# Four edits around the first feed-forward: conversions moved between engines, two down steps in f16 halves, a fold issued in pieces, a few more filler matmuls

## The chip, the cores and the metric

One Trainium2 chip, the same program on all 8 of its cores. Each core computes its own 256 of the 2048 tokens (two tiles of 128) and loads all weights itself; the cores do not talk to each other. The metric is the device time in microseconds of the slowest core, median of the runs.

## The reference

Two layers, each a cross attention and a feed-forward over experts, with a residual around each; x is 4 x 512 x 128.

```python
# layer 0
x = x + attention0(layernorm(x), ctx, ctx, mask)      # 16 heads of 8, softmax over 32 keys
xf = layernorm(x)
scores = sigmoid(xf @ gate_weight.T)                  # 32 experts, top 6 out of the top 4 groups
for e in range(32):                                   # weight c[e] is 0 where e is not picked
    routed += c[e] * ((silu(xf @ gate[e].T) * (xf @ up[e].T)) @ down[e].T)
x = x + routed + shared_expert(xf)
# layer 1
lat, ctxn = layernorm(layernorm(x)), layernorm(ctx)   # with weights and biases
attn = softmax(clip((lat @ Wq) @ (ctxn @ Wk).T * 64 ** -0.5, -11, 11))   # 16 heads of 64, 32 keys
x = x + (attn @ (ctxn @ Wv)) @ Wo + bo
xf = layernorm(x)
x = x + sum_e cw[:, e] * ((silu(xf @ w1[e]) * (xf @ w3[e])) @ w2[e])     # 4 usable experts, top 2
```

## The kernel before

It is written for the five engines by hand: each engine (TensorE, VectorE, ScalarE, GpSimd, SyncE; PE, DVE, ACT, POOL, SP in the profile) has one function in which its instructions stand in the order of issue, and semaphores tie them together. Every operand stays in SBUF. No planner reorders anything, so what stands ahead of a waiting instruction on its engine decides who waits behind it.

**The feed-forwards.** All experts of a layer are computed for all tokens, as one wide matrix cut into slots of 128 hidden rows: 17 slots in layer 0, 22 in layer 1. Two slots make a step: steps 0 to 8 belong to layer 0, steps 9 to 19 to layer 1. Of each step n, `gate(n)` and `up(n)` are matmuls of 128 by 256 columns per slot, ACT applies the silu to the gate (`gate_silu(n)`), DVE multiplies silu, up and routing weight into `hid` (`weighted_silu(n)`, `hidden(n)`), and `down(n)` adds the step to `acc_ps`. A product of f32 numbers is built of f16 halves: a weight w is scaled by 64 and split into `hi = f16(64 w)` and `lo = f16(64 w - hi)`, and three f16 matmuls per slot (hi by hi, lo by hi, hi by lo) take the place of one f32 matmul. Steps in `FLOAT_STEPS` (line 55) run their down product in plain f32 instead: all nine steps of layer 0 and step 19. An f32 matmul shows as two records in the trace.

**The splits.** The raw weights come in chunks (`CHUNKS`, line 74), named here (layer, matrix, chunk) with matrix 0 = gate, 1 = up, 2 = down. `split_high` makes the hi half on ACT. `split_low` makes the lo half: on DVE in one instruction that reads the raw and the hi half (line 318), on POOL in two, `scale_weights` (line 330, raw times 64 in place) and `less_high` (line 337, minus hi). `LO_ENGINE` says which engine has which chunk, and `lo_wait` makes PE wait for the chunk of a slot before the first matmul of that slot. PE's order in layer 0 is gate 0 to 5, up 0, gate 6, up 1, gate 7 (with the transposes of the routing weights, line 606, inside), gate 8, and then up and down in turn. The tail is `down(4)`, `down(5)`, `down(7)`, `down(8)`, `down(6)`. `gate(5)` writes the PSUM bank that `gate(2)` used, so it waits for `gate_silu(2)`. `up(0)` and `up(1)` need chunk (0,1,0).

**The root.** A layernorm takes its 1/sqrt on POOL, as a power of -0.5 on 128x2 numbers (`inverse_sigma`, line 1271), between DVE's `var_eps` (line 925) and DVE's `xn` (line 929). f0 is the norm ahead of the first feed-forward; while its root runs, DVE makes the lo half of (0,0,2).

**The fold.** In layer 1 the value projection and Wo are multiplied ahead of time: 8 matmuls of 128 by 64 stationary columns (line 676) and one for the bias row (line 679) into `up_ps`, copied to `fold_v` by ACT (line 868). They stand behind the four score matmuls (line 669). Behind them come x1 added to the result's banks (line 704, `rows_before`), the transposes of the probabilities (line 693, `turn1`) and the products with `fold_v` (line 686, `values1`). `x2_bank[1]` is the same bank as the fold's, so `rows_before(1)` waits until ACT has copied the fold.

**Fillers.** `warm(n)` (line 399) multiplies zeros into a bank that nobody reads, in places where PE waits. `acc_ps` is free for it between the uses.

Of the kernel before, what the change touches and what calls it, by code (L numbers as in the profile page):

```python
# [92 lines left out]
def build_program():  # L93
# [15 lines left out]
    with ExitStack() as stack:  # L109
# [285 lines left out]
        def _(pe):  # L395
# [276 lines left out]
            pe.wait_ge(kv_done, 4)  # L672
            pe.wait_ge(ld_wo1, 16)
            for k in range(8):
                rows, c = slice(64 * (k % 2), 64 * (k % 2) + 64), k // 2
                mm = pe.matmul(up_ps[rows, 0, c * P:(c + 1) * P], v1_pair[:, k, :, :].rearrange("p h j -> p (h j)"), wo1[:, k, :],
                               start=True, stop=(k > 0))
                if k == 0:
                    pe.matmul(up_ps[0:2 * KEYS, 0, 0:P], ones_row[:, P - KEYS:P + KEYS], rows_sb[:, P:2 * P], start=False, stop=True)
            mm.then_inc(fold_v_mm, 1)  # L680
# [724 lines left out]
```

## Time and profile before

| what | value |
|---|---|
| median of 3 runs | 89.52 us (89.5, 89.52, 90.1) |
| the profiled execution | 89.96 us |
| its slowest core, core 6: first to last instruction | 88.4 us |
| spans of the eight cores | 86.6 to 88.4 us |
| busy on core 6, share of the span | PE 90%, DVE 67%, POOL 62%, ACT 57% |
| chain that ended last, by engine | PE 69%, DVE 9%, issue 9%, DMA 4%, POOL 3%, ACT 2% |

The profiled execution took 1.56 us more than its longest span. The times below are microseconds from the span's start on the core named; a row of the timeline gives the start, the time from the first instruction's start to the last one's end, and in brackets how long the engine had been idle before, and who released it.

### The profile page before, as it was taken

How to read it: one execution, taken by the hardware profiler on the slowest of the kernel's cores; microseconds unless marked ns; L12 is line 12 of the kernel's file. 1: busy time of each engine (PE TensorE's matmuls, PEld its weight loads, DVE VectorE, ACT ScalarE, POOL GpSimd, SP SyncE). 2: the span in 40 equal slices, each digit the busy share in tenths (PEclk: the TensorE clock that was granted, in tenths of full speed). 3: DMA queues.
4: the chain of work that ended last, by engine and by line, in shares of the span. 5: the costliest groups of instructions: out<-in, count | busy, mean ns of one | idle time of the engine just before them, and what ended most of it. 6: DMA issues, size and time to landing. Idle time of an engine off the chain costs nothing.

```text
span 88.4 us, 2395 instructions; the slowest of 8 cores (86.6 to 88.4 us)
## 1 busy us (share of the span) xinstructions
PE 79.7 (90%) x652; PEld 59.6 (67%) x652; DVE 59.0 (67%) x178; ACT 50.6 (57%) x108; POOL 54.9 (62%) x64
## 2 busy tenths in 40 slices
PE   2989996789697999999999799997999999999980
PEld 1268883641485888788789367933868877778950
DVE  2077759985766579989916568855658869975510
ACT  0614934585479899600038465797778595855400
POOL 6031555995999999599003017049999686799910
PEclk9999999999999999999999999999999999999999
DMA  0799999999997100099089100000000000000001
GB/s 0 198 265 212 333 315 250 345 337 336 339 347 293 67 0 0 0 301 359 4 250 357 46 0 0 7 0 0 0 0 4 7 4 0 0 0 7 0 0 59
DMA packets 3102, 11.14 MB, mean 126 GB/s; under 512 B 489, under 2 KB 1042, under 8 KB 2578
## 3 DMA queue, kind: packets, MB, share of 16 engines
q1 hardware_dynamic: 2944, 10.84, 37.6%
q10 hardware_dynamic: 146, 0.16, 1.0%
q8 instruction: 6, 0.10, 0.4%
q14 instruction: 6, 0.05, 0.2%
HBM read 10.86 MB, written 0.13 MB: 124 GB/s over the span
## 4 chain that ended last, share of the span: by engine, by line
PE 69%; DVE 9%; issue 9%; DMA 4%; POOL 3%; ACT 2%; DVEq 0%; ACTq 0%; POOLq 0%
PE acc_ps L587 10%; PE up_ps L560 6%; PE up_ps L562 5%; PE up_ps L561 5%; DMA keys_sb<-keys 4%; PE gate_ps L532 3%; PE acc_ps L595 3%; PE acc_ps L597 2%; PE acc_ps L596 2%; PE gate_ps L533 2%; PE gate_ps L536 2%; PE acc_ps L399 2%; POOL rstd_f L1271 2%; PE m_ps L574 2%; PE m_ps L428 2%
## 5 line engine op out<-in xcount | busy, mean ns | idle before, releaser
L330 POOL TENSOR_TENSOR w_raw<-w_raw,weight_scale 128x512 f32<-128x512 f32 (+1 forms) x13 | 15.0, 1156 | 0.9 <-ACT w1hi L757 0.9
L1319 POOL TENSOR_TENSOR hid_lo<-wkv_sb,hid_hi 128x512 f16<-128x512 f32 x10 | 12.0, 1226 | 2.3 <-ACT hid_hi L819 2.3
L1150 DVE SCALAR_TENSOR_TENSOR wkv_sb<-up_ps,silu 128x512 f32<-128x512 f32 (+1 forms) x12 | 7.9, 664 | 3.4 <-PE up_ps L562 3.1
L587 PE MATMUL acc_ps<-wkv_sb,w_raw 128*128 128x256 f32 x38 | 9.4, 384 | 0.0
L399 PE MATMUL acc_ps<-zeros 128*128 128x512 f16 (+1 forms) x29 | 9.3, 446 | 0.0
L819 ACT ACTIVATE hid_hi<-wkv_sb 128x512 f16<-128x512 f32 x10 | 6.3, 627 | 5.0 <-DVE wkv_sb L1150 5.0
L337 POOL TENSOR_TENSOR w0lo<-w_raw,w0hi 128x512 f16<-128x512 f32 (+1 forms) x7 | 8.6, 1225 | 0.9
L337 POOL TENSOR_TENSOR w1lo<-w_raw,w1hi 128x640 f16<-128x640 f32 (+1 forms) x6 | 8.2, 1361 | 0.9
L757 ACT ACTIVATE w1hi<-w_raw 128x512 f16<-128x512 f32 (+1 forms) x15 | 8.7, 646 | 0.0
L587 PEld LDWEIGHTS acc_ps<-wkv_sb,w_raw 128*128 128x128 f32 x38 | 6.7, 190 | 1.1 <-issue 0.3
L318 DVE SCALAR_TENSOR_TENSOR w1lo<-w_raw,w1hi 128x512 f16<-128x512 f32 x9 | 7.1, 802 | 0.2 <-issue 0.2
L811 ACT ACTIVATE silu<-gate_ps 128x512 f32<-128x512 f32 (+1 forms) x11 | 6.2, 575 | 0.7 <-PE gate_ps L536 0.6
L761 ACT ACT_TABLE_LOAD x4 | 5.1, 1283 | 2.2 <-POOL k_pair L1280 2.1
L560 PE MATMUL up_ps<-xchi,w1hi 128*128 128x256 f16 (+1 forms) x24 | 6.1, 277 | 0.2
L562 PE MATMUL up_ps<-xchi,w1lo 128*128 128x256 f16 (+1 forms) x24 | 6.0, 273 | 0.0
L561 PE MATMUL up_ps<-xclo,w1hi 128*128 128x256 f16 (+1 forms) x24 | 6.0, 272 | 0.0
L855 ACT ACTIVATE y_t<-acc_ps 128x128 f32<-128x128 f32 x2 | 0.4, 274 | 8.8 <-PE acc_ps L587 8.8
L596 PE MATMUL acc_ps<-hid_lo,w1hi 128*128 128x256 f16 x20 | 5.5, 273 | 0.0
L597 PE MATMUL acc_ps<-hid_hi,w1lo 128*128 128x256 f16 x20 | 5.5, 273 | 0.0
L595 PE MATMUL acc_ps<-hid_hi,w1hi 128*128 128x256 f16 x20 | 5.5, 272 | 0.0
L399 PEld LDWEIGHTS acc_ps<-zeros 128*128 128x128 f16 x29 | 3.3, 118 | 2.9 <-issue 1.3
L757 ACT ACTIVATE w0hi<-w_raw 128x512 f16<-128x512 f32 (+1 forms) x8 | 5.0, 668 | 0.0
(288 smaller groups left out, 222.1 us busy)
## 6 DMA issues: line engine op xcount, KB each, us to landing
w_raw<-w_gate SPq DMA_DIRECT2D x1, 1408.0 KB, 18.7
w_raw<-w_up SPq DMA_DIRECT2D x1, 1408.0 KB, 8.4
w_raw<-w_down SPq DMA_DIRECT2D x1, 1408.0 KB, 7.0
wkv_sb<-wkv SPq DMA_DIRECT2D x1, 1024.0 KB, 10.0
w_raw<-w_gate SPq DMA_DIRECT2D x3, 256.0 KB, 5.8
w_raw<-w_up SPq DMA_DIRECT2D x1, 576.0 KB, 11.7
w_raw<-w_down SPq DMA_DIRECT2D x1, 576.0 KB, 14.4
w_raw<-w_up SPq DMA_DIRECT2D x2, 256.0 KB, 11.3
```

What stands on the lines that cost most here:

```text
L330: engine.tensor_tensor(raw[:, cols], raw[:, cols], weight_scale[:, :].broadcast_to((P, cols.stop - cols.start)), ALU.mult).then_inc(scaled, 1)
L337: engine.tensor_tensor(lo[:, which, cols], raw[which][:, cols], hi[:, which, cols], ALU.subtract).then_inc(done[layer][which], 1)
L399: pe.matmul(bank, zeros[:, 0:P], zeros[:, 0:bank.shape[-1]], start=True, stop=True)
L560: pe.matmul(bank, hi[:, 1, cols], x_hi, start=True, stop=False)
L561: pe.matmul(bank, hi[:, 1, cols], x_lo, start=False, stop=False)
L562: mm = pe.matmul(bank, lo[:, 1, cols], x_hi, start=False, stop=True)
L587: mm = pe.matmul(acc_ps[:, 0:TOK], WEIGHTS[layer][0][2][:, s * P:(s + 1) * P], hid[:, n % RING, i * TOK:(i + 1) * TOK], start=(s == 0), st ...
L595: pe.matmul(acc_ps[:, 0:TOK], hi[:, 2, cols], hid_hi[:, r, tok], start=(s == 0), stop=False)
L596: pe.matmul(acc_ps[:, 0:TOK], hi[:, 2, cols], hid_lo[:, r, tok], start=False, stop=False)
L757: act.activation(hi[:, which, cols], raw[which][:, cols], ACT.Copy, scale=SW).then_inc(whi_done[layer][which], 1)
L1150: done = dve.scalar_tensor_tensor(hid[:, r, 0:w], factor, COMB * (SW if n in FLOAT_STEPS else 1.0), silu[:, step_of(n)[1], 0:w], op0=ALU.m ...
L1319: pool.tensor_tensor(hid_lo[:, n % RING, :], hid[:, n % RING, :], hid_hi[:, n % RING, :], ALU.subtract).then_inc(lo_done, 1)
```

## The change

1. **Chunk (0,1,3)'s hi half** moves on ACT from behind `gate_silu(1)` to behind `gate_silu(4)`.
2. **The gate's lo halves of layer 0.** (0,0,2) goes from DVE, where it stood beside the root of f0, to POOL, behind the root. (0,0,0) is scaled by ACT, between the first two exponentials, so POOL only subtracts. All that POOL does up to the root, (0,0,0) and (0,0,1), is complete ahead of it.
3. **Down steps 4 and 5** leave `FLOAT_STEPS` and run in f16 halves. Their weights are the new chunk (0,2,0). ACT makes its hi half and scales it, POOL subtracts; ACT and POOL also split `hid` of the two steps (`hidden_high`, `hidden_low`). ACT's hi halves of (1,0,3) and (1,0,4) come after `hidden_high(5)`, and ACT also scales these two chunks, which POOL did.
4. **The fold** goes to `acc_ps` in three pieces: pairs 0 and 1 ahead of the transposes of layer 1's norm, in place of two fillers; bias row and pairs 2 and 3 behind them, in place of one filler; pairs 4 to 7 behind the scores. `rows_before(1)` no longer waits for the copy, and `values1(0)` stands ahead of `turn1(2)`.
5. **Two smaller ones.** One filler of 256 columns ahead of the query matmuls (line 438), and five instead of three ahead of the first attention's `values(0)` (line 468). The lo half of (1,1,0) goes from DVE to POOL.

```diff
-FLOAT_STEPS = tuple(range(STEPS0)) + (STEPS - 1,)
+FLOAT_STEPS = (0, 1, 2, 3, 6, 7, 8, STEPS - 1)
...
-CHUNKS = [[[(0, 4), (4, 8), (8, 12), (12, 17)], [(0, 4), (4, 8), (8, 12), (12, 17)], []],
+CHUNKS = [[[(0, 4), (4, 8), (8, 12), (12, 17)], [(0, 4), (4, 8), (8, 12), (12, 17)], [(8, 12)]],
...
-        LO_ENGINE = [["PPDP", "PPPP", ""], ["DDDPP", "DDDPP", "PPDDD"]]
+        LO_ENGINE = [["PPPP", "PPPP", "P"], ["DDDPP", "PDDPP", "PPDDD"]]
...
             turn_rows("q0", q_turn_bank)
             spread_keys(1)
+            warm(1, acc_ps[:, 0:TOK])
...
-            warm(3)
+            warm(5)
...
             mm.then_inc(fold_k_mm, 1)
-            warm(2)
+            def values_fold(pairs):
+                for k in pairs:
+                    rows, c = slice(64 * (k % 2), 64 * (k % 2) + 64), k // 2
+                    mm = pe.matmul(acc_ps[rows, c * P:(c + 1) * P], v1_pair[:, k, :, :].rearrange("p h j -> p (h j)"), wo1[:, k, :],
+                                   start=True, stop=(k > 0))
+                return mm
+            pe.wait_ge(y_done, TILES)
+            pe.wait_ge(kv_done, 4)
+            pe.wait_ge(ld_wo1, 16)
+            values_fold((0, 1))
             turn_rows("l1", lat_bank)
-            warm(1)
+            pe.matmul(acc_ps[0:2 * KEYS, 0:P], ones_row[:, P - KEYS:P + KEYS], rows_sb[:, P:2 * P], start=False, stop=True)
+            values_fold((2, 3))
             pe.wait_ge(fold_k_done, 1)
...
+            values_fold(range(4, 8)).then_inc(fold_v_mm, 1)
...
-                else:
-                    pe.wait_ge(fold_v_done, 1)
...
             rows_before(0)
+            rows_before(1)
             turn1(0)
             turn1(1)
-            rows_before(1)
+            values1(0)
             turn1(2)
-            values1(0)
             turn1(3)
...
             exponentials(0)
+            first_cols = chunk_cols(0, 0, 0)
+            act.wait_ge(whi_done[0][0], 1)
+            act.activation(w0_raw[0][:, first_cols], w0_raw[0][:, first_cols], ACT.Copy, scale=SW).then_inc(scaled_act, 1)
...
-            after_silu = {0: [(0, 1, 2)], 1: [(0, 1, 3)]}
+            after_silu = {0: [(0, 1, 2)], 4: [(0, 1, 3)]}
...
-            after_hidden = {2: [(1, 0, 0)], 3: [(1, 0, 1), (1, 0, 2)], 4: [(1, 0, 3)], 5: [(1, 0, 4)]}
+            after_hidden = {1: [(0, 2, 0)], 2: [(1, 0, 0)], 3: [(1, 0, 1), (1, 0, 2)], 5: [(1, 0, 3), (1, 0, 4)]}
...
+                if n == 1:
+                    scale_raw(0, 2, 0)
+            scale_raw(1, 0, 3)
+            scale_raw(1, 0, 4)
...
-            rows_and_norm("f0", out_mm, xa_bank, lambda: split_low(dve, 0, 0, 2, wlo_dve))
+            rows_and_norm("f0", out_mm, xa_bank, lambda: None)
...
-            split_low(dve, 1, 1, 0, wlo_dve)
...
-            split_low(pool, 0, 0, 0, wlo_pool)
-            scale_weights(pool, 0, 0, 1)
+            pool.wait_ge(scaled_act, 1)
+            less_high(pool, 0, 0, 0, wlo_pool)
+            split_low(pool, 0, 0, 1, wlo_pool)
             inverse_sigma("f0")
-            less_high(pool, 0, 0, 1, wlo_pool)
+            split_low(pool, 0, 0, 2, wlo_pool)
...
-            split_low(pool, 1, 0, 3, wlo_pool)
-            split_low(pool, 1, 0, 4, wlo_pool)
+            pool.wait_ge(scaled_act, 2)
+            less_high(pool, 0, 2, 0, wlo_pool)
+            for n in range(STEPS0):
+                hidden_low(n)
+            for c in (3, 4):
+                pool.wait_ge(scaled_act, c)
+                less_high(pool, 1, 0, c, wlo_pool)
             inverse_sigma("l1")
+            split_low(pool, 1, 1, 0, wlo_pool)
```

On POOL, from the lo half of the gate's first chunk to that of the up's first chunk, (0,1,0), the last row; `w0lo` is a lo half, `w_raw` a scaling, `rstd_f` the root of f0. Before:

```order
L330 TENSOR_TENSOR w_raw<-w_raw,weight_scale 128x512
L337 TENSOR_TENSOR w0lo<-w_raw,w0hi 128x512
L330 TENSOR_TENSOR w_raw<-w_raw,weight_scale 128x512
L1271 TENSOR_TENSOR rstd_f<-var_eps_f,minus_half 128x2
L337 TENSOR_TENSOR w0lo<-w_raw,w0hi 128x512
L330 TENSOR_TENSOR w_raw<-w_raw,weight_scale 128x640
L337 TENSOR_TENSOR w0lo<-w_raw,w0hi 128x640
L330 TENSOR_TENSOR w_raw<-w_raw,weight_scale 128x512
L337 TENSOR_TENSOR w0lo<-w_raw,w0hi 128x512
```

And after the change:

```order
L338 TENSOR_TENSOR w0lo<-w_raw,w0hi 128x512
L330 TENSOR_TENSOR w_raw<-w_raw,weight_scale 128x512
L338 TENSOR_TENSOR w0lo<-w_raw,w0hi 128x512
L1289 TENSOR_TENSOR rstd_f<-var_eps_f,minus_half 128x2
L330 TENSOR_TENSOR w_raw<-w_raw,weight_scale 128x512
L338 TENSOR_TENSOR w0lo<-w_raw,w0hi 128x512
L330 TENSOR_TENSOR w_raw<-w_raw,weight_scale 128x640
L338 TENSOR_TENSOR w0lo<-w_raw,w0hi 128x640
L330 TENSOR_TENSOR w_raw<-w_raw,weight_scale 128x512
L338 TENSOR_TENSOR w0lo<-w_raw,w0hi 128x512
```

Between the root and the lo half of (0,1,0) stand five instructions before and six after: one subtraction of 512 columns has gone ahead of the root, and a scaling and a subtraction, those of (0,0,2), have come in behind it.

On PE, from the folded keys (line 660) to the first sum with x1; `wo_sb,v_pair` are the pieces of the fold, `zeros` the fillers, `fold_k,o_t` the scores. Before:

```order
L660 MATMUL m_ps<-k_pair,wq_sb 128x64 x8
L399 MATMUL acc_ps<-zeros 128x512 x2
L428 MATMUL m_ps<-late_sb,xn_l 128x128
L428 MATMUL up_ps<-late_sb,xn_l 128x128
L399 MATMUL acc_ps<-zeros 128x512
L669 MATMUL gate_ps<-fold_k,o_t 128x256 x2
L669 MATMUL m_ps<-fold_k,o_t 128x256
L669 MATMUL up_ps<-fold_k,o_t 128x256
L676 MATMUL up_ps<-wo_sb,v_pair 64x128
L679 MATMUL up_ps<-rows_sb,ones_row 64x128
L676 MATMUL up_ps<-wo_sb,v_pair 64x128 x7
L704 MATMUL m_ps<-x,late_sb 128x128
```

After:

```order
L662 MATMUL m_ps<-k_pair,wq_sb 128x64 x8
L670 MATMUL acc_ps<-wo_sb,v_pair 64x128 x2
L429 MATMUL m_ps<-late_sb,xn_l 128x128
L429 MATMUL up_ps<-late_sb,xn_l 128x128
L679 MATMUL acc_ps<-rows_sb,ones_row 64x128
L670 MATMUL acc_ps<-wo_sb,v_pair 64x128 x2
L684 MATMUL gate_ps<-fold_k,o_t 128x256 x2
L684 MATMUL m_ps<-fold_k,o_t 128x256
L684 MATMUL up_ps<-fold_k,o_t 128x256
L670 MATMUL acc_ps<-wo_sb,v_pair 64x128 x4
L710 MATMUL m_ps<-x,late_sb 128x128
```

The scores now have the bias row and two pairs of the fold between them and the transposes, and only four pairs behind them.

On ACT, from the second silu of layer 0 to the copies of the key pairs. Before:

```order
L811 ACTIVATE silu<-up_ps 128x512
L757 ACTIVATE w0hi<-w_raw 128x640
L811 ACTIVATE silu<-gate_ps 128x512 x2
L811 ACTIVATE silu<-m_ps 128x512
L811 ACTIVATE silu<-gate_ps 128x512
L834 ACTIVATE k_pair<-acc_ps 64x8x32 x2
```

After:

```order
L821 ACTIVATE silu<-up_ps 128x512
L821 ACTIVATE silu<-gate_ps 128x512 x2
L821 ACTIVATE silu<-m_ps 128x512
L763 ACTIVATE w0hi<-w_raw 128x640
L821 ACTIVATE silu<-gate_ps 128x512
L844 ACTIVATE k_pair<-acc_ps 64x8x32 x2
```

The conversion has moved behind three more silus; the silu of `gate(2)` is the first of the two in `gate_ps`.

## Rows read from the trace of the kernel before

**Rows 1.** The cores: span and mean granted clock of PE, the fastest and slowest.

```profile
core 5: 86.6 us, clock 1.000
core 6: 88.4 us, clock 1.000
```

**Rows 2.** Core 0 by stretches: busy, clock and DMA as the first line says.

```profile
core 0: us, PE busy (x) PEld busy (x) DVE busy (x) ACT busy (x) POOL busy (x), PEclk, DMA share, GB/s
8.00:11.00 3.00, 3.00 (x14) 2.70 (x15) 1.83 (x6) 2.45 (x7) 2.00 (x5) 0.50 1.00 305
```

**Rows 3.** Timeline of PE on core 6, the two filler places: start, length, instructions, idle before.

```profile
9.42 1.06 PE L399 MATMUL acc_ps<-zeros 128*128 128x256 f16 x4
...
15.76 0.30 PE L468 MATMUL up_ps<-probs_t,vblock 128*32 128x32 f32 x13 [0.97 <-DVE probs_t L1000]
```

**Rows 4.** Timeline of POOL on core 6: the roots and the lo halves.

```profile
20.89 1.06 POOL L1271 TENSOR_TENSOR rstd_f<-var_eps_f,minus_half 128x2 f32<-128x2 f32 x1 [0.97 <-DVE var_eps_f L925]
21.92 1.14 POOL L337 TENSOR_TENSOR w0lo<-w_raw,w0hi 128x512 f16<-128x512 f32 x1
23.04 1.24 POOL L330 TENSOR_TENSOR w_raw<-w_raw,weight_scale 128x640 f32<-128x640 f32 x1
...
25.78 1.04 POOL L330 TENSOR_TENSOR w_raw<-w_raw,weight_scale 128x512 f32<-128x512 f32 x1
26.96 1.16 POOL L337 TENSOR_TENSOR w0lo<-w_raw,w0hi 128x512 f16<-128x512 f32 x1
...
47.92 0.69 POOL L1271 TENSOR_TENSOR rstd_l<-var_eps_l,minus_half 128x2 f32<-128x2 f32 x1 [6.00 <-DVE var_eps_l L925]
```

**Rows 5.** Timeline of DVE on core 6.

```profile
20.69 0.69 DVE L318 SCALAR_TENSOR_TENSOR w0lo<-w_raw,w0hi 128x512 f16<-128x512 f32 x1
22.05 0.73 DVE L929 TENSOR_SCALAR xn_f<-gate_ps,mv_f,rstd_f 128x128 f32<-128x128 f32 x2 [0.68 <-POOL rstd_f L1271]
...
37.94 0.68 DVE L1147 TENSOR_TENSOR wkv_sb<-m_ps,xchi 128x512 f32<-128x512 f32 x1
...
41.09 1.37 DVE L318 SCALAR_TENSOR_TENSOR w1lo<-w_raw,w1hi 128x512 f16<-128x512 f32 x1
```

**Rows 6.** Timeline of ACT on core 6, around the silu of step 2.

```profile
26.54 0.74 ACT L757 ACTIVATE w0hi<-w_raw 128x640 f16<-128x640 f32 x1
27.16 1.08 ACT L811 ACTIVATE silu<-gate_ps 128x512 f32<-128x512 f32 x2
```

**Rows 7.** Timeline of PE on core 6, first feed-forward.

```profile
28.01 0.27 PE L532 MATMUL gate_ps<-xhi,w0hi 128*128 128x256 f16 x1 [0.50 <-ACT silu L811]
...
28.66 0.27 PE L560 MATMUL up_ps<-xhi,w0hi 128*128 128x256 f16 x1
...
41.41 4.20 PE L587 MATMUL acc_ps<-wkv_sb,w_raw 128*128 128x256 f32 x18
45.45 0.38 PE L651 MATMUL m_ps<-xa,late_sb 128*128 128x128 f32 x2
```

**Rows 8.** Timeline of PE on core 6, scores and fold.

```profile
49.59 0.30 PE L428 MATMUL up_ps<-late_sb,xn_l 128*128 128x128 f32 x1
...
50.27 1.10 PE L669 MATMUL gate_ps<-fold_k,o_t 128*128 128x256 f32 x4 [0.16 <-ACT o_t L862]
...
52.53 0.43 PE L679 MATMUL up_ps<-rows_sb,ones_row 1*64 1x128 f32 x2
52.89 1.09 PE L676 MATMUL up_ps<-wo_sb,v_pair 128*64 128x128 f32 x14
53.91 0.49 PE L704 MATMUL m_ps<-x,late_sb 128*128 128x128 f32 x2
```

**Rows 9.** Timeline of DVE and PE on core 6, last transpose of the probabilities.

```profile
55.00 0.42 DVE L1201 TENSOR_TENSOR probs<-probs,row_inv 128x256 f32<-128x256 f32 x1
...
55.42 0.67 PE L686 MATMUL m_ps<-fold_v,probs_t 128*128 128x128 f32 x4
55.93 0.38 PE L693 MATMUL gate_ps<-late_sb,probs 128*128 128x128 f32 x2
```

More of the change, by code:

```diff
@@ L249, in build_program @@
         whi_done = [[sem(f"whi{y}_{k}") for k in range(3)] for y in (0, 1)]
-        LO_ENGINE = [["PPDP", "PPPP", ""], ["DDDPP", "DDDPP", "PPDDD"]]
+        LO_ENGINE = [["PPPP", "PPPP", "P"], ["DDDPP", "PDDPP", "PPDDD"]]
         wlo_dve, wlo_pool = ([[sem(f"wlo_{e}{y}_{k}") if e in LO_ENGINE[y][k] else None for k in range(3)] for y in (0, 1)] for e in "DP")
-        scaled = sem("scaled")
+        scaled, scaled_act = sem("scaled"), sem("scaled_act")
         ghi_done, glo_done = sem("ghi_done"), sem("glo_done")
@@ L335, in less_high @@
             cols = chunk_cols(layer, which, c)
-            engine.wait_ge(scaled, scaled_count[0])
+            if scaled_count[0]:
+                engine.wait_ge(scaled, scaled_count[0])
             engine.tensor_tensor(lo[:, which, cols], raw[which][:, cols], hi[:, which, cols], ALU.subtract).then_inc(done[layer][which], 1)
@@ L670, in _ @@
                           start=True, stop=True).then_inc(score1_mm, 1)
[L672 to L680, printed above, removed]
+            values_fold(range(4, 8)).then_inc(fold_v_mm, 1)
             def values1(u):
@@ L843, in _, with scale_raw @@
             gate_silu(STEPS0 - 2)
-            after_hidden = {2: [(1, 0, 0)], 3: [(1, 0, 1), (1, 0, 2)], 4: [(1, 0, 3)], 5: [(1, 0, 4)]}
+            after_hidden = {1: [(0, 2, 0)], 2: [(1, 0, 0)], 3: [(1, 0, 1), (1, 0, 2)], 5: [(1, 0, 3), (1, 0, 4)]}
+            def scale_raw(layer, which, c):
+                raw, cols = WEIGHTS[layer][0][which], chunk_cols(layer, which, c)
+                act.wait_ge(whi_done[layer][which], c + 1)
+                act.activation(raw[:, cols], raw[:, cols], ACT.Copy, scale=SW).then_inc(scaled_act, 1)
             for n in range(STEPS0):
@@ L865, in _ @@
                 act.activation(probs1[:, u // 2, unit_cols(u)], score1_bank[u], ACT.Exp, scale=SCALE1).then_inc(exp1_done, 1)
-                if u == UNITS - 1:
-                    act.wait_ge(fold_v_mm, 1)
-                    act.activation(fold_v[:, :, :], up_ps[:, 0, :].rearrange("p (c d) -> p c d", c=4), ACT.Copy).then_inc(fold_v_done, 1)
+            act.wait_ge(fold_v_mm, 1)
+            act.activation(fold_v[:, :, :], acc_ps[:, :].rearrange("p (c d) -> p c d", c=4), ACT.Copy).then_inc(fold_v_done, 1)
             for u in range(UNITS):
```

## The prediction

> **What bounds the kernel now.** I read the cores first, then the chain that ended last by engine, then the timeline of PE with its idle times, and at each idle time the timeline of the engine named as the releaser. The chain is PE for 69% of the span, so an edit counts only where it moves the start of a PE stretch or shortens one. The reader is to see three things. The spans differ by 1.8 us between cores that run the same program [rows 1], and the difference arises ahead of the first attention: in core 0 PE ran at a granted clock of 0.50, the 1.2 GHz level, from 8 to 11 us [rows 2], and on core 6 the fillers of 256 columns at 9.42 take 0.21 us each [rows 3], which is the lower level too (256 columns in f16 take 0.11 us at 28.01 [rows 7]). Second, from 23.8 to 45.5 us PE is nearly gapless, with one stop of note: `gate(5)` at 28.01, after 0.50 us of waiting for a silu [rows 7]. Third, around the layernorms PE waits for a chain of small DVE and POOL instructions.
>
> **The root of f0.** POOL's power takes 1.06 us for 128x2 numbers at 20.89, while the same instruction for l1 takes 0.69 [rows 4]. The difference in the rows is the neighbour: DVE's split of (0,0,2) runs from 20.69 to 21.38 [rows 5] on top of the first. With it gone I take 0.69, so the normalised rows, and PE's first gate, start 0.37 earlier. Bounds: 0 if the neighbour is not the cause, 0.37 if it is.
>
> **The silu.** ACT's conversion of (0,1,3) starts at 26.54, and the silu of step 2 follows at 27.16 [rows 6], just ahead of the stop at 28.01. Behind the fifth silu it no longer stands there. PE finished issuing gate 4 at about 27.35, so `gate(5)` would start there, less 0.37 for the root: 26.98 in place of 28.01, finished issuing at 27.63. POOL needs that hi half only some 5 us later. So far PE is 1.03 us ahead.
>
> **What is late next: the up chunk on POOL.** `up(0)` needs the lo half of (0,1,0), the instruction at 26.96, done at 28.12; before, PE came for it at 28.66 [rows 4, 7], so 0.54 of slack. Between the root and that instruction POOL now has a scaling and a subtraction for (0,0,2) more and one subtraction less. From the rows: a subtraction of 512 costs 1.12 from start to start (21.92 to 23.04), the 640 pair 2.74 (23.04 to 25.78), a 512 pair 1.18 + 1.16 = 2.34 to its end. After: root starts at 20.89, next instruction 0.66 later at 21.55, the new pair until 23.84 (2.29, from start to start), the 640 pair until 26.58, the (0,1,0) pair done at 28.92. With 0.13 until PE's first matmul, `up(0)` starts at 29.05: 0.39 later than before, after a wait of 1.4 us. Everything gained up to there is lost and 0.39 more, since PE is in order and from `up(0)` to the end of the step has no idle time in which to make it up. Term: +0.39. Bounds: -1.0 (POOL is not late at all) to +0.76 (the root stays at 1.06). The later up chunks do not decide: (0,1,1) would be done at 31.2, and PE comes for it at 32.3.
>
> **Down steps 4 and 5.** Nine slots in f32 take 41.41 to 45.45, 0.449 per slot [rows 7]. A slot in f16 halves is three matmuls of 0.109 (28.01 to 28.66 is six), 0.327. Four slots: 4 x 0.122 = -0.49. The price is work elsewhere. ACT: one conversion and three scalings of 0.6 to 0.7 and two `hidden_high`, beside 8 us in which it had nothing to do. POOL: the subtraction of (0,2,0), until about 37.4, two `hidden_low` of 1.16 (as the subtraction at 26.96 [rows 4]) and the two of (1,0,3) and (1,0,4), whose scalings it has lost. `hid(5)` is written by DVE at 37.94 + 0.68 [rows 5], with the shift 39.0; ACT's hi half by 39.7, POOL's two lo halves by 40.4 and 41.5. PE comes for `down(4)` at 41.80 and for `down(5)` at 42.45: 1 us of slack. Term: -0.49; bounds -0.49 and 0 (the tail waits for something else, below). SP issues the load of the next up matrix 0.8 later, as POOL's (0,1,3) is later; its reader comes after 46, and it had landed at 44.
>
> **The fold.** Taken out of the stretch behind the scores are half of the pairs, the bias row and the wait of `rows_before(1)`, and `turn1(3)`, which waited behind `values1(0)`, now goes first. DVE's last product ends at 55.42 and PE took its transposes at 55.93 [rows 9]; 0.13 is what such a handover takes, so -0.38. From there PE has the same gapless 1.5 us to do. But the front of it grows. Before, a filler stood between the second transpose at 49.59 and the scores at 50.27 [rows 8]. Now: transpose issued 49.70, change of tile shape 0.10, the bias row 0.36 (52.53 to 52.89), two pairs 0.24 (2 of 7 in the 0.82 from 52.89 to where the change back begins), and the change back 0.20 (53.91 less about 53.71): the scores start at 50.60. Term: +0.33 on everything behind the scores, since exp, clip, sums and inverses follow them as a chain. Pairs 0 and 1 ahead of the transposes take some 0.6 in a stretch where PE waited 0.30 after two fillers of 0.43; hidden. Net of the fold: -0.05; bounds -0.38 (bias row and pairs fit into the gap) to +0.25 (PE is still late for the last transpose). The lo half of (1,1,0) lies on POOL between 48.6 and 50.9, where it had nothing to do until 52.8: nothing.
>
> By the Trainium skill (TensorEngine Tiling (Array Packing), Tiling Modes, Key Properties) changing the tiling mode drains TensorE. It speaks against cutting the fold: each of three pieces brings a change in and out. [...]
>
> **Fillers.** The 256 columns ahead of the query matmuls come on a path that was gapless on the slow cores, at half clock: +0.10 of the 0.21, as a wait of about 0.1 was there. Bounds 0 and 0.21. Two fillers of 512 more ahead of 15.76 fit into the 0.97 [rows 3]. On core 0 they may keep the clock up, but the slowest core decides.
>
> **The sum.** +0.10 + 0.39 - 0.49 - 0.05 = -0.05 on the profiled execution's 89.96: 89.9. That execution was 0.44 above the median of 89.52, so the forecast for the median is 89.4, rounded down a little for the cores that may gain at the start. A measurement tells about 1% here, 0.9 us; the forecast is no change.
>
> **The rivals.**
>
> *PE finds its up chunk ready.* If DVE's companion work had slowed POOL elsewhere too, or POOL's pairs run faster than in the rows, the 1.03 us won ahead of `up(0)` stays: 89.5 - 1.03 - 0.49 + 0.05 = 88.0; with half of it 88.6. For it: nothing else is wrong with the arithmetic of the gap. Against: the same POOL rows have the same lengths in all pairs of the trace. 14%.
>
> *DVE and POOL collide in the tail.* DVE's split of (1,0,0) took 1.37 at 41.09, beside a POOL instruction, against 0.69 for the same form [rows 5]. The product for `down(7)` stands behind it. Now POOL's two subtractions of (1,0,3) and (1,0,4) begin at about 41.7, where DVE's split begins at 41.5. If POOL gets in first, the product for step 7 is ready at about 43.5 instead of 42.8, while PE, made faster, comes at 43.1: the f16 steps' gain is spent on a wait, +0.45 to the sum, 89.9: still no change. 15%, and its time is in the range.
> By the Trainium skill (GPSIMD Engine Reference, Key points) GpSimd shares its SBUF interfaces with VectorE, and instructions with two SBUF inputs contend; DVE's splits are such. The 1.06 and the 1.37 agree.
>
> *The clock falls in the new gap.* This one ends on the other side. PE now idles 1.4 us ahead of `up(0)`, more than anywhere else between 16 us and the end. On core 0 the clock went to 0.50 for three microseconds after a stretch of small matmuls with pauses [rows 2]. If a core loses it at 29, three microseconds of matmuls take twice as long, +1.5 us: 91.0. It decides from the point where some core shows under 1.00 behind 28 us. Against: the 0.97 ahead of 15.76 [rows 3] and the pauses at 22 cost no core its clock. 10%.
>
> *The change as forecast*, 61%.
>
> **How the numbers follow.** Forecast 89.4. The range goes down to the half-won gap, 88.5, and up to the collision with some of the upper bounds (root 0.37), 90.2; it leaves out most of the clock rival and of the full gain. Faster by over 1%: the first rival and a tail of the forecast, 0.18. Slower by over 1%: the clock and the upper bounds together, 0.14. Within 1%: 0.68.
>
> **What would show it.** Root of f0 at 0.69; `gate(5)` without an ACT wait; `up(0)` with a POOL wait of 1.2 to 1.5 us, at 0.3 to 0.5 later than before; the stretch from there to line 651 shorter by 0.5; scores 0.3 later after the second transpose, the last `turn1` 0.1 behind DVE's product. Wrong would be: no POOL wait ahead of `up(0)`, a wait ahead of the first f16 down matmul, or a PE clock under 1.00 after 28 us.

## The result

| | before | changed |
|---|---|---|
| median, us | 89.63 (89.50 to 90.10, 4 executions) | 91.17 (90.48 to 91.19, 4 executions) |
| ratio, 95% interval | | 1.0144 (1.0083 to 1.0205) |
| mean span of a core, us | 87.59 (144 spans) | 88.70 (32 spans) |

The changed kernel is slower by 1.4%. The forecast was 89.4 with a range up to 90.2: the time moved the other way, and past the end of the range. The 144 spans of the kernel before are from 18 executions of a later session, with a median of 89.6. In some experiments many executions had cores at a granted clock near 0.87; there I give no whole time, or only the ratio to the kernel before in the same session, and read stages on a core that was granted 1.00 throughout, unless I say otherwise.

One measure carries most of what follows: the distance from the start of DVE's `var_eps` of f0 to a later row of the same core. It leaves out the start, where cores differ by up to 2 us. On cores at full clock it repeats within 0.03 us, in the same execution and in others, with two exceptions: core 1 of e10, where it is 0.97 longer (PE stood idle for 0.80 at one matmul of the gate, and the trace names nothing that it waited for), and core 3 of e15, where it is 0.15 shorter. For the changed kernel, core 3:

```profile
core 3: 89.7 us, clock 1.000
```
```profile
20.75 0.17 DVE L944 TENSOR_SCALAR var_eps_f<-mv_f 128x2 f32<-128x2 f32 x1
...
87.14 0.42 DVE L1282 SCALAR_TENSOR_TENSOR y_t<-acc_ps,x_cols 128x256 f32<-128x256 f32 x1 [2.29 <-PE acc_ps L599]
```

That is 66.39. The kernel before, core 6, has 85.88 - 20.57 = 65.31:

```profile
20.57 0.17 DVE L925 TENSOR_SCALAR var_eps_f<-mv_f 128x2 f32<-128x2 f32 x1
...
85.88 0.42 DVE L1264 SCALAR_TENSOR_TENSOR y_t<-acc_ps,x_cols 128x256 f32<-128x256 f32 x1 [2.29 <-PE acc_ps L597]
```

The difference, 1.08, is what the mean core lost (88.70 - 87.59 = 1.11). The other 0.4 of the 1.54 between the medians is not placed: f0 starts only 0.18 later in the slowest profiled core (20.75 against 20.57). A part of it may be the clock, see under rival 3.

**The root and the first up step.** POOL's timeline, changed kernel, answers to [rows 4]:

```profile
21.07 0.71 POOL L1289 TENSOR_TENSOR rstd_f<-var_eps_f,minus_half 128x2 f32<-128x2 f32 x1 [0.89 <-DVE var_eps_f L944]
21.75 1.03 POOL L330 TENSOR_TENSOR w_raw<-w_raw,weight_scale 128x512 f32<-128x512 f32 x1
...
25.44 1.40 POOL L338 TENSOR_TENSOR w0lo<-w_raw,w0hi 128x640 f16<-128x640 f32 x1
26.80 1.04 POOL L330 TENSOR_TENSOR w_raw<-w_raw,weight_scale 128x512 f32<-128x512 f32 x1
28.33 1.15 POOL L338 TENSOR_TENSOR w0lo<-w_raw,w0hi 128x512 f16<-128x512 f32 x1 [0.49 <-POOL w_raw L330]
```

The root is back at 0.71. But between the scaling of (0,1,0), which ends at 27.84, and its subtraction POOL stands idle for 0.49 us, where such a handover takes 0.14 in the pairs above it. The name in the bracket is that of POOL's own scaling, which was done: the trace shows no other engine that held it. All eight cores show 0.48 or 0.49. PE's timeline, answers to [rows 7]:

```profile
27.18 0.27 PE L534 MATMUL gate_ps<-xhi,w0hi 128*128 128x256 f16 x1
...
29.63 0.27 PE L562 MATMUL up_ps<-xhi,w0hi 128*128 128x256 f16 x1 [1.63 <-POOL w0lo L338]
...
42.37 0.27 PE L597 MATMUL acc_ps<-hid_hi,w0hi 128*128 128x256 f16 x1
...
43.68 2.32 PE L589 MATMUL acc_ps<-wkv_sb,w_raw 128*128 128x256 f32 x10
45.84 0.39 PE L653 MATMUL m_ps<-xa,late_sb 128*128 128x128 f32 x2
```

`gate(5)` waits for nothing, `up(0)` for 1.63 us. The tail goes from 42.37 to 45.84, 3.47 where it was 4.04.

**The fold.** PE's timeline, answers to [rows 8, 9]; the third row is the bias row, and the scores follow the second transpose by 0.96, where it was 0.68:

```profile
49.98 0.30 PE L429 MATMUL up_ps<-late_sb,xn_l 128*128 128x128 f32 x1
50.21 0.43 PE L679 MATMUL acc_ps<-rows_sb,ones_row 1*64 1x128 f32 x2
50.57 0.44 PE L670 MATMUL acc_ps<-wo_sb,v_pair 128*64 128x128 f32 x4
50.94 0.92 PE L684 MATMUL gate_ps<-fold_k,o_t 128*128 128x256 f32 x3
...
55.27 0.41 PE L701 MATMUL m_ps<-late_sb,probs 128*128 128x128 f32 x2 [0.61 <-POOL probs L1355]
55.66 0.68 PE L694 MATMUL m_ps<-fold_v,probs_t 128*128 128x128 f32 x4
56.18 0.60 PE L701 MATMUL gate_ps<-late_sb,probs 128*128 128x128 f32 x4
```

Values (L694) come ahead of turns 2 and 3, which stand together in the last row.

**Layer 1, where I had forecast nothing.** DVE of the kernel before on core 6, rows that did not stand ahead of the prediction, then POOL beside it:

```profile
65.32 0.28 DVE L1232 COPY comb_t<-m_ps 8x256 f16<-8x256 f16 x1 [0.69 <-PE m_ps L606]
65.78 0.72 DVE L318 SCALAR_TENSOR_TENSOR w1lo<-w_raw,w1hi 128x512 f16<-128x512 f32 x1 [0.18 <-issue]
66.42 0.74 DVE L1241 TENSOR_TENSOR weighted<-m_ps,xf 128x256 f32<-128x256 f32 x2
67.44 1.60 DVE L1245 SCALAR_TENSOR_TENSOR xclo<-weighted,xchi 128x256 f16<-128x256 f32 x2 [0.28 <-ACT xchi L893]
```
```profile
67.47 1.29 POOL L330 TENSOR_TENSOR w_raw<-w_raw,weight_scale 128x512 f32<-128x512 f32 x1
```

The same in the changed kernel:

```profile
65.99 0.28 DVE L1250 COPY comb_t<-m_ps 8x256 f16<-8x256 f16 x1 [0.69 <-PE m_ps L608]
66.20 0.97 DVE L318 SCALAR_TENSOR_TENSOR w1lo<-w_raw,w1hi 128x512 f16<-128x512 f32 x1
67.42 0.76 DVE L1259 TENSOR_TENSOR weighted<-m_ps,xf 128x256 f32<-128x256 f32 x2 [0.26 <-PE m_ps L737]
68.46 2.30 DVE L1263 SCALAR_TENSOR_TENSOR xclo<-weighted,xchi 128x256 f16<-128x256 f32 x2 [0.28 <-ACT xchi L912]
```
```profile
68.15 1.03 POOL L330 TENSOR_TENSOR w_raw<-w_raw,weight_scale 128x512 f32<-128x512 f32 x1
69.32 1.16 POOL L338 TENSOR_TENSOR w1lo<-w_raw,w1hi 128x512 f16<-128x512 f32 x1
```

From the copy of `comb_t` to the first `xclo` it is 2.12 before and 2.47 now, and from there to the end 0.24 more. Read who comes first. Before, DVE's `xclo` starts at 67.44 and POOL's scaling 0.03 later: DVE's pair takes 1.60 and POOL's scaling, alone 1.03, takes 1.29. Now POOL has started at 68.15 and DVE comes at 68.46: POOL takes its 1.03, DVE's pair 2.30.

By the Trainium skill (SBUF — State Buffer, SBUF: two separate sides) the port pair that VectorE and GpSimd share is an exclusive lock between a VectorE instruction with two SBUF inputs and a GpSimd one that reads SBUF: whichever starts first has it for the whole instruction, and the other is blocked. The trace agrees: where DVE is first its two instructions take 0.42 and 1.26 and POOL's 1.29, where POOL is first they take 1.00 and 1.38 and POOL's 1.03.

The table gives the distance from `var_eps` of f0 of the two kernels and the experiments, in us, each from rows of one core at full clock, good to 0.01. `y_t` is ACT's first row of layer 0's result, and the last product is DVE's last with `row_inv`, ahead of the last transpose. e4, e11 and e12 are missing, as no profiled core of theirs kept the full clock.

| kernel | up(0) | y_t | scores | last product | last statistics of f1 | xclo pair (length) | last of DVE |
|---|---|---|---|---|---|---|---|
| before | 8.09 | 25.14 | 29.70 | 34.43 | 37.19 | 46.87 (1.60) | 65.31 |
| changed | 8.87 | 25.35 | 30.19 | 34.94 | 37.67 | 47.71 (2.30) | 66.39 |
| e1 | 7.08 | 23.55 | 28.39 | 33.15 | 35.88 | 45.57 (1.60) | 64.01 |
| e2 | 7.70 | 24.78 | 29.35 | 34.08 | 36.83 | 46.52 (1.60) | 64.96 |
| e3 | 8.85 | 25.35 | 29.92 | 34.64 | 37.40 | 47.45 (2.30) | 66.12 |
| e5, e10, e16 | 7.08 | 23.56 | 28.13 | 32.85 | 35.61 | 45.30 (1.60) | 63.74 |
| e6 | 8.52 | 25.01 | 29.86 | 34.61 | 37.35 | 47.04 (1.60) | 65.47 |
| e7 | 8.12 | 24.62 | 29.19 | 33.92 | 36.68 | 46.38 (1.61) | 64.81 |
| e8 | 8.86 | 25.34 | 30.18 | 34.93 | 37.87 | 47.90 (2.30) | 66.57 |
| e9 | 7.09 | 23.93 | 28.50 | 33.22 | 35.98 | 45.68 (1.60) | 64.12 |
| e13 | 8.53 | 25.03 | 29.87 | 34.63 | 37.36 | 47.39 (2.30) | 66.07 |
| e14 | 8.53 | 25.02 | 29.87 | 34.62 | 37.35 | 47.41 (2.28) | 66.07 |
| e15 | 8.85 | 25.34 | 30.18 | 34.93 | 37.67 | 47.36 (1.60) | 65.80 |

### The profile page after: what moved, and what is told of

Its sections match the earlier page's. It is cut to its first block, busy times and chain, and to the rows that moved or that the text cites. A ratio compares the mean times of both kernels' runs of the same rounds, so it can differ in the third digit from the quotient of the medians.

```text
span 89.7 us, 2431 instructions; the slowest of 8 cores (87.7 to 89.7 us)
## 1 busy us (share of the span) xinstructions
PE 79.9 (89%) x656; PEld 59.9 (67%) x656; DVE 59.4 (66%) x176; ACT 54.6 (61%) x115; POOL 59.2 (66%) x68
## 4 chain that ended last, share of the span: by engine, by line
PE 65%; POOL 11%; DVE 8%; issue 6%; DMA 4%; ACT 2%; ACTq 1%; DVEq 0%; POOLq 0%
PE acc_ps L589 7%; PE up_ps L562 6%; PE up_ps L563 5%; PE up_ps L564 5%; DMA rows_sb<-rows 4%; POOL w0lo L338 4%; POOL w_raw L330 4%; PE acc_ps L400 4%; PE acc_ps L597 3%; PE acc_ps L599 3%; PE acc_ps L598 3%; PE m_ps L576 2%; PE gate_ps L452 2%; ACT probs L885 2%; POOL rstd_f L1289 2%
## 5 line engine op out<-in xcount | busy, mean ns | idle before, releaser
L1338 POOL TENSOR_TENSOR hid_lo<-wkv_sb,hid_hi 128x512 f16<-128x512 f32 x12 | 14.3, 1217 | 5.0 <-ACT hid_hi L829 5.0
L330 POOL TENSOR_TENSOR w_raw<-w_raw,weight_scale 128x512 f32<-128x512 f32 (+1 forms) x12 | 13.3, 1109 | 0.0
L338 POOL TENSOR_TENSOR w0lo<-w_raw,w0hi 128x512 f16<-128x512 f32 (+1 forms) x9 | 10.9, 1212 | 1.4 <-POOL w_raw L330 0.5
L829 ACT ACTIVATE hid_hi<-wkv_sb 128x512 f16<-128x512 f32 x12 | 7.5, 629 | 6.7 <-DVE wkv_sb L1169 5.4
L338 POOL TENSOR_TENSOR w1lo<-w_raw,w1hi 128x640 f16<-128x640 f32 (+1 forms) x7 | 9.9, 1425 | 1.0 <-ACT w_raw L859 0.3
L589 PE MATMUL acc_ps<-wkv_sb,w_raw 128*128 128x256 f32 x30 | 7.6, 383 | 0.0
L562 PE MATMUL up_ps<-xhi,w0hi 128*128 128x256 f16 x17 | 4.6, 272 | 1.6 <-POOL w0lo L338 1.6
L763 ACT ACTIVATE w0hi<-w_raw 128x512 f16<-128x512 f32 (+1 forms) x9 | 5.6, 662 | 0.0
L589 PEld LDWEIGHTS acc_ps<-wkv_sb,w_raw 128*128 128x128 f32 x30 | 5.2, 190 | 0.6
```

Source lines behind the costliest of these rows:

```text
L330: engine.tensor_tensor(raw[:, cols], raw[:, cols], weight_scale[:, :].broadcast_to((P, cols.stop - cols.start)), ALU.mult).then_inc(scaled, 1)
L338: engine.tensor_tensor(lo[:, which, cols], raw[which][:, cols], hi[:, which, cols], ALU.subtract).then_inc(done[layer][which], 1)
L562: pe.matmul(bank, hi[:, 1, cols], x_hi, start=True, stop=False)
L589: mm = pe.matmul(acc_ps[:, 0:TOK], WEIGHTS[layer][0][2][:, s * P:(s + 1) * P], hid[:, n % RING, i * TOK:(i + 1) * TOK], start=(s == 0), st ...
L763: act.activation(hi[:, which, cols], raw[which][:, cols], ACT.Copy, scale=SW).then_inc(whi_done[layer][which], 1)
L1338: pool.tensor_tensor(hid_lo[:, n % RING, :], hid[:, n % RING, :], hid_hi[:, n % RING, :], ALU.subtract).then_inc(lo_done, 1)
```

## The experiments

**e1: the chunk (0,0,2) off POOL.** From the changed kernel:

```diff
-        LO_ENGINE = [["PPPP", "PPPP", "P"], ...
+        LO_ENGINE = [["PPDP", "PPPP", "P"], ...
             keep_rows(xa, xa_bank, xa_done)
+            split_low(dve, 0, 0, 2, wlo_dve)
-            split_low(pool, 0, 0, 2, wlo_pool)
```

> The changed kernel, but the lo half of gate chunk (0,0,2) is made by DVE, behind its copies of the layer-0 rows, and no longer by POOL. Theory A (POOL's queue ahead of up(0) is the largest part of the loss): POOL is relieved of 1.04 + 1.16 + two gaps = 2.3 us, so the 1.63 us wait ahead of up(0) goes to 0 or 0.2, up(0) starts about 1.5 us earlier against var_eps of f0, and the whole is 1.0 to 1.6 us faster than the changed kernel, 89.6 to 90.2. Rival B (the later PE stages wait for something else that POOL's delay only hides): the wait goes, but less than 0.5 us of it reaches the end. The idle 0.49 us of POOL inside its pair for (0,1,0): if it belongs to a count of instructions on POOL, it shows up two instructions later in the program; if to that place (a neighbour on DVE or ACT), it stays there.

The wait ahead of `up(0)` is gone, it starts 1.79 earlier, and all of it reaches the end with 0.59 more from layer 1: 64.01 against 66.39. Theory A. Against the kernel before, `up(0)` is 1.01 earlier, the 1.03 of my arithmetic for the gap. POOL's idle stretch, core 0, is now two instructions later, in the pair of (0,1,1), off the path:

```profile
24.98 1.16 POOL L338 TENSOR_TENSOR w0lo<-w_raw,w0hi 128x512 f16<-128x512 f32 x1
26.10 1.03 POOL L330 TENSOR_TENSOR w_raw<-w_raw,weight_scale 128x512 f32<-128x512 f32 x1
27.62 1.16 POOL L338 TENSOR_TENSOR w0lo<-w_raw,w0hi 128x512 f16<-128x512 f32 x1 [0.48 <-ACT w0hi L763]
```

**e12: the same, but the split beside the root,** `lambda: split_low(dve, 0, 0, 2, wlo_dve)` as in the kernel before.

> The changed kernel with DVE's split of (0,0,2) back where it stood, beside POOL's root of f0, and POOL relieved of it. Against e1 it differs in that place alone. Theory A (the split beside the root is what makes the root take 1.06): root 1.06, up(0) 0.35 to 0.4 later than e1 (7.42 to 7.5 behind var_eps of f0), the same difference at the end. Rival B: root 0.71 also here, up(0) at 7.1.

The root takes 1.06 again, and `up(0)` comes at 7.43, 0.35 later than in e1; core 0, shown here, had the full clock up to there. The neighbour is the cause of the slow root:

```profile
19.94 0.69 DVE L318 SCALAR_TENSOR_TENSOR w0lo<-w_raw,w0hi 128x512 f16<-128x512 f32 x1
```
```profile
20.14 1.06 POOL L1289 TENSOR_TENSOR rstd_f<-var_eps_f,minus_half 128x2 f32<-128x2 f32 x1 [0.85 <-DVE var_eps_f L944]
```

**e2: the silu alone.** From the kernel before:

```diff
-            after_silu = {0: [(0, 1, 2)], 1: [(0, 1, 3)]}
+            after_silu = {0: [(0, 1, 2)], 4: [(0, 1, 3)]}
```

> The kernel before with the conversion of (0,1,3) moved behind the fifth silu, and nothing else. POOL's queue is as before, its chunk for up(0) done at about 28.1, so PE gains what stood between that and its arrival: gate(5) without its 0.50 us wait, up(0) about 0.4 us earlier, the whole 0.3 to 0.5 us faster than before (89.1 to 89.3). Rival: the conversion at its new place makes ACT late for a later silu, and the whole is as before or slower.

65.31 became 64.96, ratio 0.996 (0.993 to 0.999): the wait ahead of `gate(5)` is gone, and `up(0)` is 0.39 earlier, then held by POOL's chunk.

**e7: the down steps alone.** From the kernel before: `FLOAT_STEPS`, the chunk of down, the scalings on ACT and the order of POOL's tail as in the change, nothing else.

> The kernel before with down steps 4 and 5 in f16 halves, their scaling on ACT, and nothing else of the change. Theory A: the stretch from up(0) to y_t is shorter by 0.57 as in the changed kernel (17.05 to 16.48), and so is the whole: var_eps to end 64.74. Rival B (DVE and POOL collide in the tail, as their phases are others here): a wait ahead of a down step, 0.1 to 0.5 less of a gain. No change in layer 1: DVE has as many instructions as before.

From `up(0)` to `y_t` 16.50 instead of 17.05; in all 0.50 less, ratio 0.995 (0.992 to 0.997). No wait in the tail: rival B fell.

**e3: the fold back in one piece.** The PE code of the fold, the turns and the values, and the place of ACT's copy of it, as in the kernel before.

> The changed kernel with the fold of v1 and wo1 back in one piece behind the scores, into the old bank, with the old order of the turns. Theory A (the fold in pieces costs): the scores start 0.68 instead of 0.96 us behind the second transpose, the last turn comes 0.4 behind DVE's product as before, the last values 0.2 to 0.3 us earlier against the second transpose, the whole 0.2 to 0.4 us faster than the changed kernel. Rival B (the fold gains, as the change means it to): 0.2 to 0.4 us slower.

66.12 against 66.39: the pieces cost 0.27, all of it ahead of the scores (4.57 against 4.84 from `y_t`).

**e8: the order that I had priced.**

```diff
-            values1(0)
             turn1(2)
             turn1(3)
+            values1(0)
```

> The changed kernel with all four turns ahead of the first values, the order that the forecast priced. Theory A (values(0) standing ahead of turns 2 and 3 is what ate the forecast 0.38): the last turn starts 0.13 behind DVE's last product, and the last values end earlier against it by 0.2 to 0.4 (2.73 to 2.35-2.5 from that product to the last statistics of f1). Rival B (the copies of ACT, 0.38 each and in order, bound it): the turn is early, the statistics less than 0.15 earlier.

From the last product to the last statistics it is 2.94 instead of 2.73: slower by 0.2. (The ratio to before, 1.019, 1.011 to 1.027, also holds cores whose clock fell, see under rival 3.) The early turn does not help: values(0), which then stands behind it, brings the first statistics of f1 0.39 later.

**e4: the lo half of (1,1,0) back on DVE.**

> The changed kernel with the lo half of (1,1,0) back on DVE, ahead of that of (1,1,1), and off POOL. It has one DVE instruction more ahead of the f1 norm than the changed kernel, and two POOL instructions fewer. Theory A (the 0.6 us lost between the f1 norm and the second xclo comes from where DVE's split of (1,1,2) falls against POOL's scaling, and that from an idle stretch of 0.18 us on DVE that depends on how many instructions DVE has had): the idle stretch comes back or moves by one instruction, and the xclo pair takes 1.6 or 2.3 us with it, not something between. Rival B (the lo half of (1,1,0) on POOL has an effect of its own): the pair takes 1.6 us again with no change in DVE's idle time. Whole: 90.5 to 91.2.

Ratio to before 1.012 (1.007 to 1.017), so no gain of note over the changed kernel. The profiled cores were granted 0.87, and the pair took 2.18 with an idle 0.38 ahead of the weighted rows; at another pace of PE this decides nothing. On cores granted 0.87 the same pair takes 1.72 in e2 and 2.18 in e5, which have 1.60 at full clock, and 1.83 in e3, which has 2.30: it has no two fixed lengths, but follows who starts first and by how much. e15 decides the question at full clock, with the split left on POOL.

**e5: e1 and e3 together.**

> The version of e1 (DVE splits (0,0,2) behind its copies of the rows) with the fold of e3 (in one piece, behind the scores, old order of turns). If the two effects are independent, the way from var_eps of f0 to the last instruction is 64.0 us (e1) less 0.27 (e3) = 63.74 on a core at full clock, against 65.31 in the kernel before and 66.38 in the changed one; the whole is 1.5 us faster than before, near 88.0, ratio 0.982. Rival: the fold brings a new phase of DVE against POOL in layer 1, and the xclo pair goes from 1.60 back to 2.3; then 64.3.

**e10 and e16: the same kernel again.**

> The kernel of e5 again, timed on another occasion. 63.77 us from var_eps of f0 to the end against 65.31: ratio 0.982 to 0.986, the whole near 88.1.

> The kernel of e5 a third time, to time it beside the three others: var_eps of f0 to end 63.77 us against 65.31 in the kernel before and 66.38 in the changed one; ratio to the kernel before 0.982 to 0.988.

63.74 to 63.77 in all three, core 1 of e10 apart: 64.01 less 0.27, the effects add. e5 gives no ratio, as each of its executions had cores near 0.87 and those of the kernel before beside it did not. The timing that counts is e16: 88.13 us, ratio 0.982 (0.979 to 0.985); e10 had 0.988 (0.984 to 0.992). This version beats both kernels.

**e6: seven instructions that do nothing.** From the changed kernel:

```diff
+        pad = sb("pad", [P, 16])
+            dve.memset(pad[:, 8:9], 0.0)
             dve.wait_ge(kp_done, 1)
+            for i in range(6):
+                pool.memset(pad[:, i:i + 1], 0.0)
             pool.wait_ge(vkeys_done, 2)
```

> The changed kernel with instructions added that do nothing: six memsets of one column on POOL while it waits for the keys, and one on DVE while it waits for the first key projection. Theory A (an idle stretch comes at a fixed number of instructions on each engine): POOL's idle 0.49 us moves six instructions forward, from inside the pair for (0,1,0) to just ahead of the root of f0, where POOL waits anyway, so up(0) starts 0.35 to 0.49 earlier (8.4 to 8.5 us behind var_eps of f0, not 8.87); DVE's unexplained 0.26 us ahead of the first weighted rows of layer 1 goes or moves one instruction forward, behind its split, and the xclo pair takes 1.60 instead of 2.30 us. var_eps to end: about 65.2 to 65.6 instead of 66.38. Rival B (they belong to these places): both stay, and the whole is that of the changed kernel.

89.53 us, ratio 0.997 (0.994 to 1.000), where the changed kernel has 1.014. POOL's idle stretch is gone, `up(0)` 0.35 earlier; the `xclo` pair takes 1.60; and the first attention, of which I had expected nothing, is 0.42 shorter.

**e13, e14, e15: which of them did what.** Two memsets on POOL; six on POOL; one on DVE.

> The changed kernel with two memsets of one column on POOL ahead of its wait for the keys' transposes. Theory A (POOL's idle stretch sits at a fixed count of its instructions): it moves two instructions forward, from the subtraction of (0,1,0) to the subtraction of (0,0,3), still ahead of the chunk for up(0), so up(0) stays at 8.87 behind var_eps of f0. Rival B (any added instruction removes it): 8.4 to 8.5.

> The changed kernel with the six memsets of e6 on POOL and none on DVE. Theory A: up(0) at 8.53 as in e6, the stretch from first masked scores to turned probabilities 3.84 as in the changed kernel, the idle 0.26 ahead of the weighted rows of layer 1 still there and the xclo pair at 2.30: var_eps to end 66.38 - 0.34 = 66.04, unless the phase of POOL in layer 1 moves with it.

> The changed kernel with the one memset of e6 on DVE and none on POOL. Theory A: 3.42 instead of 3.84 in the first attention; up(0) still at 8.87; no idle stretch ahead of the weighted rows of layer 1, xclo pair 1.60: var_eps to end 66.38 - 0.57 = 65.81, the whole 1.0 us faster than the changed kernel (0.42 + 0.57). Rival B: the xclo pair stays at 2.30, since it was POOL's memsets that shifted it in e6.

e14 and e15 came out as expected, within 0.03: 66.07 and 65.80. With 0.42 less in the first attention e15's ratio to the kernel before is 1.005 (1.001 to 1.008), where e13 and e14 have 1.008 and 1.010. e15, core 1, DVE and POOL, with POOL's scaling again just behind DVE:

```profile
64.89 0.28 DVE L1252 COPY comb_t<-m_ps 8x256 f16<-8x256 f16 x1 [0.69 <-PE m_ps L609]
65.09 0.97 DVE L319 SCALAR_TENSOR_TENSOR w1lo<-w_raw,w1hi 128x512 f16<-128x512 f32 x1
65.99 0.74 DVE L1261 TENSOR_TENSOR weighted<-m_ps,xf 128x256 f32<-128x256 f32 x2
67.01 1.60 DVE L1265 SCALAR_TENSOR_TENSOR xclo<-weighted,xchi 128x256 f16<-128x256 f32 x2 [0.28 <-ACT xchi L913]
```
```profile
67.04 1.29 POOL L331 TENSOR_TENSOR w_raw<-w_raw,weight_scale 128x512 f32<-128x512 f32 x1
```

So PE was not what the weighted rows waited for in the changed kernel, whatever the bracket says: with the idle 0.26 gone and nothing changed on PE, they start at once. In e13 my theory fell: two memsets should have moved POOL's stretch to another place ahead of `up(0)`, and it went away, in all eight cores, with the same 8.53 as in e14.

**e9: e5 with the seven memsets.**

> The version of e5 (split of (0,0,2) on DVE behind its copies, fold in one piece) with the added memsets of e6 (six on POOL, one on DVE). From e6 against the changed kernel: the stretch from the first masked scores to the first turned probabilities is 3.42 instead of 3.84 us, so 0.42 comes ahead of var_eps of f0; behind it the 63.77 us of e5 stay, since POOL's idle stretch stood off the path there. Sum against the kernel before: 1.54 + 0.42 = about 2.0 us, median near 87.7, ratio 0.978. Rival: the one DVE memset brings DVE's idle stretch of layer 1 back to the place that it had in the kernel before; nothing is lost by it there, as the xclo pair took 1.60 in that kernel.

The ratio is 0.984 (0.979 to 0.989), against 0.988 (0.984 to 0.992) for e10 in the same session: no gain that can be told. The 0.42 came in the first attention, but 0.36 went again between `up(0)` and `y_t`. DVE's product for a later step idled 0.55 there, on core 0, where e5 has 0.17 at the same row:

```profile
33.90 0.69 DVE L1143 TENSOR_TENSOR xchi<-up_ps,silu 128x512 f32<-128x512 f32 x1 [0.55 <-PE up_ps L565]
```

**e11: the kernel before with one memset on DVE.**

> The kernel before with one memset of one column on DVE added, and nothing else. Theory A (DVE stands idle for 0.42 us at a fixed count of its instructions, which lies at the second row maximum of the first attention): the stretch from first masked scores to first turned probabilities 3.42 instead of 3.84, the whole 0.4 us faster (ratio 0.995); from var_eps to end 65.31 less at most 0.1. Rival B (six memsets on POOL did it in e6): 3.84 as before, and no gain.

The first attention is 3.42 on all eight cores, but the ratio is 1.000 (0.996 to 1.005). The memset took the stretch off one place. DVE's other stretch moved by one instruction: in e2, at the same clock of 0.87, core 0 idles 0.20 ahead of the split behind the copy of `comb_t` and 1.33 ahead of that copy, and in e11 none and 1.68. From the last statistics of f1 to the `xclo` pair this changes nothing (11.00 against 10.99). So the rows do not show where the 0.42 went.

## Why the prediction was wrong

Three steps failed: the term for POOL's queue ahead of `up(0)` was half of what it cost (+0.39 for +0.78), the -0.38 behind the fold did not come, and layer 1 behind the fold was put at nothing and cost +0.60. The steps one by one:

- **Root.** Right: 0.71 for 0.69, and e12 shows the cause.
- **Silu.** Right: no wait ahead of `gate(5)`, and all of it lost again at `up(0)`.
- **The up chunk on POOL, +0.39.** Right in mechanism, wrong in size: +0.78, past my upper bound of +0.76, after a wait of 1.63 for 1.4. Of the 0.39 between, 0.34 is POOL's idle stretch (e14: 8.53 without it, +0.44). I added lengths and handovers from rows that had no such stretch, and my upper bound held only a slow root. Rival 1 stood on the same sum: with POOL relieved (e1) the gap gives 1.01 of the 1.03.
- **Down steps, -0.49.** Right, a little more: -0.57 in the changed kernel, -0.55 in e7. The four slots give 1.80 - 1.31 = 0.49; the five others ran at 0.43 a slot and not 0.45. The collision in the tail, rival 2, did not come: no wait of PE in the tail, in the changed kernel or in e7.
- **The fold, -0.05.** This failed in sign: +0.27 (e3). Its front was right, +0.28 for +0.33. Its back, -0.38, did not come, from two faults. I read the order wrongly: the change puts values(0) ahead of turns 2 and 3. And with the order that I had priced, e8 is slower still: I took the work behind the last turn as unchanged, but what no longer stands ahead of it then stands behind it.
- **Layer 1, nothing.** The largest miss: +0.60. Of it 0.35 is where DVE's idle stretch now falls, and 0.24 that POOL's scaling then gets in ahead of DVE's `xclo` pair; e15 takes both away with one memset, far from the place. My list of what would show the change right or wrong ended at the fold.
- **Fillers, +0.10.** Open. From ACT's `kp_t` to the first masked scores the mean is 5.36 over the 112 profiled cores with the filler and 5.30 over the 32 without, where single cores differ by up to 2.0. The two fillers more ahead of `values(0)` have no run of their own; the first attention is 3.84 in both kernels.
- **The clock, rival 3.** It did not come at the gap ahead of `up(0)`: core 3 was granted 1.00 throughout, with a gap of 1.63. But it came elsewhere, and I had overlooked it: with the fold in pieces, in 7 of 72 profiled cores (in e1, e4, e8, e12 and e14) the granted clock went to 0.50 for 3.4 us around the start of the scores; with the fold in one piece, in none of 72. The scores of e14, core 0 and then core 1:

```profile
48.56 1.99 PE L685 MATMUL gate_ps<-fold_k,o_t 128*128 128x256 f32 x4
```
```profile
49.54 1.13 PE L685 MATMUL gate_ps<-fold_k,o_t 128*128 128x256 f32 x4
```

Ahead of them both cores did the same: a piece of the fold, a wait of 0.32, the transposes, the next piece. Core 0 has 67.31 to the last of DVE where core 1 has 66.06. In the changed kernel's profiled execution no core shows it, so it is not in the 1.08; whether it is in the other 0.4, and whether the fillers that the pieces replaced are what had kept the clock up, no run shows.

The sum of the stages: +0.78 - 0.57 + 0.27 + 0.60 = 1.08. Forecast were +0.39 - 0.49 - 0.05 = -0.15. Of the 1.23 between, 0.93 are the two idle stretches and the port, 0.32 the fold; the rest of the up chunk and the down steps nearly cancel.

## What to carry to other kernels

Where an instruction is taken off one engine's queue, price the queue that gets it up to the point where PE waits: here 2.3 us on POOL cost 1.8, and on DVE behind its row copies nothing that PE waited for (in e1 POOL's scaling beside it took 1.49 for 1.04, off the path). When two kernels differ later than the change, compare the stages at a fixed distance from a common row, on cores at one clock, before looking for a cause. Work that stands ahead of a late event on PE does not vanish when it is moved behind it.
